# A state-space block on eight cores: feature stores spread over steps, taps moved to VectorE, x1 in one operation, one image half kept in its bank, sums over states in 64x64 blocks

**Profile.** How to read it: one execution, slowest core, us unless ns; L and a number is a source line. 1 busy time by engine, 2 the same in 40 slices (tenths; PEclk the granted TensorE clock), 3 DMA queues, 4 the chain that set the end, 5 groups by cost and what they waited for, 6 DMA issues and landing times. The chain is left out here.

```text
span 553.9 us, 8788 instructions; the slowest of 8 cores (543.6 to 553.9 us)
## 1 busy us (share of the span) xinstructions
PE 460.6 (83%) x3320; PEld 217.2 (39%) x3320; DVE 424.5 (77%) x419; ACT 298.5 (54%) x565; POOL 346.8 (63%) x228
## 2 busy tenths in 40 slices
PE   5898797989987865899767555998599999998996
PEld 4332121222221211354111111342267777886884
DVE  2373999999999999999999999899534347543651
ACT  1388696586464574755577433245135518762473
POOL 4435999949996899999789999997110043000400
PEclk9799899999998999999989999899879999999999
DMA  6602974745775885685966578793060000000000
GB/s 149 165 3 55 235 186 116 188 112 143 184 193 137 192 201 151 153 215 150 216 160 150 151 180 195 179 241 96 1 238 1 1 2 2 1 1 1 2 2 15
DMA packets 22298, 65.99 MB, mean 119 GB/s; under 512 B 5088, under 2 KB 7200, under 8 KB 22000
## 3 DMA queue, kind: packets, MB, share of 16 engines
q1 hardware_dynamic: 21232, 63.78, 45.9%
q0 software_dynamic: 768, 1.57, 1.6%
q10 hardware_dynamic: 256, 0.08, 0.1%
HBM read 63.91 MB, written 1.51 MB: 118 GB/s over the span
## 5 line engine op out<-in xcount | busy, mean ns | idle before, releaser
L1066 POOL TENSOR_TENSOR m_dBx<-m_dtx,m_brep 128x1024 f32<-128x1024 f32 x95 | 223.8, 2380 | 23.1 <-DVE m_hst L1195 15.2
L825 ACT ACTIVATE m_dA<-m_dt,m_aneg 128x512 f32<-128x512 f32 x180 | 119.2, 684 | 127.6 <-DVE m_hst L1199 97.7
L508 PE MATMUL m_crep<-m_bcs,m_pickf 64*64 64x512 f32 x712 | 98.1, 624 | 55.7 <-DVE m_hst L1175 55.7
L1199 DVE TENSOR_TENSOR_SCAN m_hst<-m_dA,m_dBx 128x1024 f32<-128x1024 f32 x60 | 136.9, 2282 | 1.8 <-POOL m_dBx L1066 1.4
L564 PE MATMUL m_acc<-m_hst,ident 64*64 64x512 f32 (+1 forms) x768 | 106.6, 612 | 4.1 <-DVE m_hst L1175 2.2
L1175 DVE TENSOR_TENSOR m_hst<-m_hst,m_crep 128x1024 f32<-128x1024 f32 x86 | 103.1, 1199 | 5.5 <-PE m_crep L508 4.9
L1745 POOL COPY t_xw<-t_xnp 97x100 f32<-97x100 f32 (+2 forms) x66 | 15.9, 294 | 101.0 <-DVE t_xnp L1871 101.0
L508 PEld LDWEIGHTS m_crep<-m_bcs,m_pickf 64*64 64x64 f32 x712 | 19.0, 132 | 122.0 <-DVE m_hst L1175 103.0
L564 PEld LDWEIGHTS m_acc<-m_hst,ident 64*64 64x64 f32 (+1 forms) x768 | 30.5, 136 | 64.4 <-issue 52.7
L1206 DVE TENSOR_TENSOR_SCAN m_hst<-m_dA,m_hst,m_dBx 128x512 f32<-128x512 f32 x30 | 38.5, 1283 | 1.1
L1202 DVE TENSOR_TENSOR_SCAN m_hst<-m_dA,m_dBx 128x512 f32<-128x512 f32 x30 | 36.5, 1218 | 0.2 <-POOL m_dBx L1066 0.2
(11 more groups left out here) (268 smaller groups left out, 713.9 us busy)
## 6 DMA issues: line engine op xcount, KB each, us to landing
m_brep<-bc SPq DMA_DIRECT2D x190, 256.0 KB
m_crow<-bc SPq DMA_DIRECT2D x20, 256.0 KB, 5.7
t_table<-in_table SPq DMA_DIRECT2D x1, 1526.0 KB, 8.2
t_table<-in_table SPq DMA_DIRECT2D x1, 1045.5 KB, 10.4
m_brep<-in_x SPq DMA_DIRECT2D x2, 384.0 KB, 3.9
feat<-m_fe SPq DMA_DIRECT2D x4, 192.0 KB, 2.9
m_hst<-in_w_in SPq DMA_DIRECT2D x1, 672.0 KB
m_cw<-in_convw SPq DMA_DIRECT2D x1, 672.0 KB, 8.2
```

Source lines behind the costliest of these rows:

```text
L508: return pe.matmul(dst[LO * i:LO * i + LO], pickf[rows, at, i:i + 1].broadcast_to([LO, LO]), half(bcs[rows, t, :], h), start=True, stop=True)
L825: nc.scalar.activation(dA_half(q), half(dt[:, i % DT_RING, :], h), ACT.Exp, scale=aneg[:, t, j, s:s + 1]).then_inc(dA_done, 1)
L1066: pool.tensor_tensor(dBx[:, g % B_RING, :], dtx[:, i % DTX_RING, :], brep[:, g % R_RING, :], ALU.mult).then_inc(dBx_done, 1)
L1199: dve.tensor_tensor_scan(out, dA[:, a:a + L], inp, 0.0, ALU.mult, ALU.add).then_inc(scan_done, 1)
```

**Starting point.**

| | before |
|---|---|
| time, median of 3 | 553.29 us (552.51 to 554.41) |
| profiled execution | 555.71 us; its slowest core's span is 553.9 us |
| spans of the 8 cores | 543.6 to 553.9 us |
| VectorE busy | 424.5 us (77%) |
| TensorE busy | 460.6 us (83%) |
| GpSimd busy | 346.8 us (63%) |
| ScalarE busy | 298.5 us (54%) |
| mean granted TensorE clock, slowest core | 0.968 |
| TensorE clock in 40 slices, in tenths | 9799899999998999999989999899879999999999 |

**Task.**

```python
xh = silu(causal_conv(xh, 4 taps) + cb)            # per branch, 192 channels, 1024 tokens
dt = softplus(dt_proj(dbl[..., :12]) + dtb)
def step(s, inp):                                  # 16 states
    s = s * exp(dt * A) + (dt * x) * B
    return s, sum over states of s * C
y = (ys + xh * D) * silu(z)
out = y @ out_proj.T
# kernel terms: xn = (x - mean) * rstd, gate = sigmoid(mean of the 4 branches' out)
# x1 = gate * xn + x                               # input of the attention layers
```

**Change tried.** The convolution's second half of tile 2 is done by VectorE from PSUM instead of by GpSimd from scaled copies of ScalarE. VectorE also takes two first-tile operations from GpSimd. The four feature stores go out at steps 58, 60, 62 and 64, each behind the load of B, instead of together at 62. The ten GpSimd products keep their number (26 becomes 34, 46 becomes 45), and step 93's sum is now deferred. No replicate is doubled and every sum takes 64 rows. One half of the earlier image part stays in its PSUM bank. x1 is (gate + 1/rstd) * xn, which leaves out the mean; the mean is added in the residual of the first attention layer.

```diff
+CV_AT = {at + (LAG if n else 1): n for at, (n, taps) in CONV_AT.items() if taps[-1] == TAPS - 1}
-FEAT_AT, BACK_AT = 62, {g: kt for kt, g in enumerate([69, 70, 73, 75, 79, 81, 83, 84])}
+FEAT_AT, BACK_AT = {58 + 2 * n: n for n in range(KT // 2)}, {g: kt for kt, g in enumerate([69, 70, 71, 72, 80, 82, 84, 85])}
-POOL_C = [26, 37, 46, 58, 61, 80, 87, 90, 93, 94]
-DEFER = [c for c in POOL_C if c % NS < NS - 1 and c + 1 not in POOL_C and c + 2 < STEPS]
+POOL_C = [34, 37, 45, 58, 61, 80, 87, 90, 93, 94]
+DEFER = [c for c in POOL_C if c % NS < NS - 1 and c + 2 < STEPS]
...
-            sp.wait_ge(dBx_done, STEPS - 1)
-            sp.dma_start(xs, d["x"]).then_inc(x_back, 16)
...
             bias_row(2)
+            bias_row(3)
             for w in range(2):
                 spreads(0, w)
-            pe.wait_ge(wln_done, 3)
+            pe.wait_ge(wln_done, BR)
             turn_tokens(1)
-            pe.wait_ge(lrs_done, 1)
-            bias_row(3)
             center(1)
...
-            keep_warm(3, spare[0])
+            keep_warm(5, spare[0])
             pe.wait_ge(taps_done, 3 * (TAPS - 1))
-            keep_warm(4, spare[0])
+            keep_warm(2, spare[0])
...
+                for _ in range(2 if u == TILES else 1):
+                    for h in range(2):
+                        mm = pe.matmul(z_bank(u)[LO * h:LO * h + LO], w_ln[...], seq[...], start=True, stop=True)
...
-                twice = g - 1 in POOL_C and g not in SIDE
-                for _ in range(2 if twice else 1):
...
-                        rows = slice(0, P) if g + 1 in POOL_C and g + 1 not in SIDE else own
+                        rows, own = slice(LO * b, LO * b + LO), slice(LO * b, LO * b + LO)
                         mm = pe.matmul(half(acc, b)[LO * h:LO * h + LO], ident[rows, own], half(hst[rows, g % H_RING, :], h),
...
-            pe.wait_ge(scan_done, STEPS)
-            pe.wait_ge(pre_done, 2)
-            for h in range(2):
-                pe.matmul(half(img_ps, h)[0:C], ident[0:C, 0:C], half(img, h), start=True, stop=False)
+            pe.wait_ge(scan_done, STEPS - 1)
+            pe.wait_ge(pre_done, 1)
+            pe.matmul(img_ps[0][0:C], ident[0:C, 0:C], img, start=True, stop=False)
             total(STEPS - 1)
...
-            newest_pool(0)
-            newest(0, 1)
-            newest(1, 1)
-            newest_pool(1)
+            newest_pool()
+            for j in range(TILES):
+                newest(j, 1)
...
-            for h in range(2):
-                act.wait_ge(taps_done, 2 * (h + 1) * (TAPS - 1))
-                silu_half(1, h, xh[:, 1, :])
-                act.wait_ge(pool_taps, (h + 1) * (TAPS - 1))
-                silu_half(2, h, xh[:, 2, :])
+            silu_half(1, 0, xh[:, 1, :])
+            act.wait_ge(pool_taps, TAPS - 1)
+            silu_half(2, 0, xh[:, 2, :])
+            act.wait_ge(taps_done, 4 * (TAPS - 1))
+            silu_half(1, 1, xh[:, 1, :])
+            act.wait_ge(w_ld, 16 * 4)
+            take_bc(0, 0, spare[0])
+            act.wait_ge(taps_done, 5 * (TAPS - 1))
+            silu_half(2, 1, xh[:, 2, :])
             nc.scalar.preload_act_table_set(LN_EXP)
-            act.wait_ge(w_ld, 16 * 4)
-            for h in range(2):
-                take_bc(0, h, spare[h])
+            take_bc(0, 1, spare[1])
...
-            for j in range(DVE_TILES):
+            for j in range(TILES):
                 earlier_taps(j, 1)
...
             one_less(0)
-            dve.wait_ge(half_rest, 1)
-            dve.tensor_tensor(half(r_sp, 0), half(e_sp, 0), half(r_sp, 0), ALU.subtract).then_inc(half_rest, 1)
+            lost(0)
             one_less(1)
             ramp(0)
+            lost(1)
             first_dt(0)
             ramp(1)
+            first_dtx(0)
             first_dt(1)
...
-                dve.tensor_tensor(half(xg, h), half(gate, h), half(xn, h), ALU.mult).then_inc(xg_done, 1)
-                dve.wait_ge(xg_done, h + 1)
-                dve.wait_ge(x_back, 16)
-                dve.tensor_tensor(half(x1, h), half(xg, h), half(xs, h), ALU.add).then_inc(x1_done, 1)
+                dve.scalar_tensor_tensor(half(x1, h), half(gate, h), sd[:, :], half(xn, h), ALU.add, ALU.mult).then_inc(x1_done, 1)
...
-                dve.tensor_tensor(x[:, bass.ts(t, P)], x1[:, bass.ts(t, P)], ps_v[0:C, 0:P], ALU.add).then_inc(x2_done, 1)
+                dve.scalar_tensor_tensor(x[:, bass.ts(t, P)], x1[:, bass.ts(t, P)], mean[:, :], ps_v[0:C, 0:P], ALU.add, ALU.add).then_inc(x2_done, 1)
```

More of the change, by code:

```diff
@@ L100 @@
     x1: object
+    mean: object
     bst: object
@@ L153, in mamba @@
         grstd = sb("m_grstd", [C, 1])
+        sd = sb("m_sd", [C, 1])
         idx = sb("m_idx", [P, KT], U32)
@@ L185, in mamba @@
         gat, xr = fe, [crow[0:C, h, :] for h in range(2)]
-        img = fe[0:C].rearrange("c k i o -> c (k i o)")[:, 0:L]
+        img = fe[0:C].rearrange("c k i o -> c (k i o)")[:, 0:HALF]
         e_sp, r_sp = tmp[:, 0, :], tmp[:, 1, :]
         back = cw[:, :, :, :].rearrange("p i t o -> p (i t o)").rearrange("p (k i c) -> p k i c", k=KT, i=2)
-        gate, xg = dtx[0:C, 0, :], dtx[0:C, 1, :]
+        gate = dtx[0:C, 0, :]
         acc = ps("m_acc", [P, L])
@@ L201, in mamba @@
         var_ps = [half(acc, 0), half(acc, 1), half(acc, 1), dA[:, HALF:L]]
-        lnb_ps = [b[0:CB, 0:2 * DI] for b in (*spare, half(crep, 1), half(acc, 0))]
+        lnb_ps = [b[0:CB, 0:2 * DI] for b in (*spare, half(crep, 1), half(crep, 0))]
         plain = [dt[:, 1 + n, :] for n in range(TAPS - 1)]
-        img_ps = dA[:, 0:L]
         x_in = sem("m_x_in")
-        x_back = sem("m_x_back")
         gdev_in = sem("m_gdev_in")
@@ L302, in mamba @@
         gate_done = sem("m_gate_done")
-        xg_done = sem("m_xg_done")
         x1_done = sem("m_x1_done")
@@ L317, in dA_half @@
             return dA[:, (q % DA_RING) * HALF:(q % DA_RING + 1) * HALF]
+        img_ps = [dA_half(FIRST[STEPS - 1] + 2), work]
         def b_loads(g):
@@ L381, in _ @@
                     store_c(1)
[L382 to L386, removed]
                 sp.wait_ge(dBx_done, g - R_RING)
@@ L390, in _ @@
                     load_c(g - 1)
-            sp.wait_ge(dBx_done, STEPS - 1)
-            sp.dma_start(xs, d["x"]).then_inc(x_back, 16)
+                if g in FEAT_AT:
+                    n = FEAT_AT[g]
+                    sp.wait_ge(fe_done, n + 1)
+                    sp.dma_start(d["feat"][2 * n * P:2 * (n + 1) * P].rearrange("(k p) c -> p k c", p=P),
+                                 fe[:, 2 * n:2 * n + 2, :, :].rearrange("p k i c -> p k (i c)")).then_inc(feat_out, 16)
             sp.wait_ge(feat_out, 16 * (KT // 2))
@@ L464, in _ @@
             bias_row(2)
+            bias_row(3)
             for w in range(2):
                 spreads(0, w)
-            pe.wait_ge(wln_done, 3)
+            pe.wait_ge(wln_done, BR)
             turn_tokens(1)
-            pe.wait_ge(lrs_done, 1)
-            bias_row(3)
             center(1)
             pe.wait_ge(pad_set, 2)
-            pe.wait_ge(wln_done, BR)
             pe.wait_ge(tn_done, 1)
@@ L524, in project_z @@
                     pe.wait_ge(z_done, u)
-                for h in range(2):
-                    mm = pe.matmul(z_bank(u)[LO * h:LO * h + LO], w_ln[:, 2 * t + i, DI + LO * j:DI + LO * j + LO],
-                                   seq[:, 2 * t + i, PAD + HALF * h:PAD + HALF * (h + 1)], start=True, stop=True)
+                for _ in range(2 if u == TILES else 1):
+                    for h in range(2):
+                        mm = pe.matmul(z_bank(u)[LO * h:LO * h + LO], w_ln[:, 2 * t + i, DI + LO * j:DI + LO * j + LO],
+                                       seq[:, 2 * t + i, PAD + HALF * h:PAD + HALF * (h + 1)], start=True, stop=True)
                 mm.then_inc(z_mm, 1)
@@ L540, in replicate @@
                     pe.wait_ge(hC_done, dve_products(g))
-                twice = g - 1 in POOL_C and g not in SIDE
-                for _ in range(2 if twice else 1):
-                    for i in range(2):
-                        for h in range(2):
-                            mm = one_hot(s, slice(LO * h, LO * h + LO), i, h, t, half(crep, h))
+                for i in range(2):
+                    for h in range(2):
+                        mm = one_hot(s, slice(LO * h, LO * h + LO), i, h, t, half(crep, h))
                 mm.then_inc(crep_mm, 1)
@@ L561, in total @@
                     for h in range(2):
-                        own = slice(LO * b, LO * b + LO)
-                        rows = slice(0, P) if g + 1 in POOL_C and g + 1 not in SIDE else own
+                        rows, own = slice(LO * b, LO * b + LO), slice(LO * b, LO * b + LO)
                         mm = pe.matmul(half(acc, b)[LO * h:LO * h + LO], ident[rows, own], half(hst[rows, g % H_RING, :], h),
@@ L600, in image, with image_back @@
                 return mm
-            def image_back(h, i, dst):
+            def image_back(h, i, dst, stop):
                 for k in range(KT // 2):
```

(61 more changed lines are left out.)

**Predicted.** The prediction took VectorE to set the pace from 58 to 389 us, with gains only before and behind that stretch. It summed 553.3 - 2.0 - 1.3 - 1.4 = 548.6 us, with a range of 545.5 to 552.0 us.

**Effect.** The kernel now needs 1.1% less time.

The kernel after the change takes 547.26 us (median of 4 runs, 546.01 to 547.39); the kernel before, in the same job, 553.07 us. The ratio is 0.9886 with a 95% interval of 0.9863 to 0.991: 5.8 us faster by the medians.

A forecast was written before the change was run, and what follows sets the result against it.

The forecast's parts named there:

- Nothing for the scans' stretch as a whole: From 58 to 389 us: moved stores, one moved GpSimd product and undoubled TensorE sums win little; counted as nothing.
- Ahead of the scans, -2.0 us: Before the scans: without ScalarE's copies and GpSimd's adds, the table load, SiLUs and following chain move up about 2.0 us.
- At the end, -1.3 us: Around VectorE's last product: deferring step 93's sum removes a 1.09 us wait, one image half is out of the way; -1.3 us.
- x1 in one operation, -1.4 us: Behind the sigmoid: two adds of 0.69 us go, as x1 is one operation per half; -1.4 us.
- The strongest way to the other side: In the scans: less TensorE work lowers its clock, VectorE waits a microsecond more at five to eight steps; 555 us; slower: 0.06.

**Why the prediction was right in the time, and which of its steps were wrong.**

The forecast was 548.6 us, faster; measured were 547.26 us. The main cause of the gain is one that the forecast put at nothing: four stores that no longer hold up the loads behind them in the DMA queue, about half of the 5.8 us. The steps of the reasoning:

- **"Nothing for the scans' stretch as a whole" was wrong.** It looked only at VectorE's waits for TensorE and took the feature stores for harmless, since the trace of the slowest core showed few waits for GpSimd. The stores stood in the same queue as the loads of B. That queue reached them seven steps ahead of the scans, and waited there 6.6 to 9.1 us for features not yet copied; GpSimd then idled 0.7 to 5.4 us for B, VectorE waited up to 2.7 us on five of the eight cores, and the next scan from SBUF took 3.7 to 4.5 us instead of 2.3 beside a GpSimd product. With only the stores spread (and the gathers' steps that go with them), the kernel before took 549.84 us beside 552.73 us (ratio 0.993); with only these put back, the ratio of the kernel after rose from 0.9886 to 0.9942. The five cores that waited were the five slowest (546.6 to 553.9 us), so the time of the slowest core gains more than the stretch does in the mean of the cores (1.7 to 2.1 us). Less the wait ahead of the last product, which the forecast counts at the end, the whole stretch shrank by 1.4 us in the mean (2.50 less 1.15): the stores gave more than that, and new waits took part of it back.
- **Ahead of the scans, -2.0 us was forecast; it was 1.7 us** (24.05 to 22.65 us and 6.26 to 6.00 us, mean of the cores). The mechanism was right in the trace: ScalarE's copies and GpSimd's adds left the chain, worth 0.9 us of this stretch when put back alone, and the last add of dt fell from 1.25 us to 0.69 us. Not foreseen was that ScalarE would stand 2.1 us behind TensorE, for the copy that the new order puts ahead of the last SiLU. In the mean span of the cores the 0.9 us did not show (542.57 us with them put back, 542.53 us without).
- **At the end, -1.3 us for the last replicate and the image half was forecast; the wait of 1.09 us ahead of the last product went, but 0.6 us came back** between that product and the gating. Both reasons given were wrong or incomplete. The credit for the wait went to the order, with the sum of step 93 behind the last replicate; with that order undone and nothing else, no core waits. The replicate no longer doubled, 1.03 us in place of 1.95, is enough, and so is the order. The image half was said to be out of the way; it starts behind a sum that waits for GpSimd, after the last product has ended, and halving it gave 0.2 us where the clock held. What came back is the granted clock: on four of eight cores the image half and the last sum ran at the lower level (0.54 granted over 3.7 us on one of them) and gating came at 3.7 to 4.0 us instead of 2.3.
- **x1 in one operation, -1.4 us, was right**: 8.17 to 6.85 us on seven of the eight cores (8.75 us on one, with the clock at its lower level).

The strongest way to the other side was that undoubled matmuls lower the clock and bring new waits. The clock did fall a little (0.976 to 0.968, mean of the cores), and one core had 6.6 us of waits for replicated rows. With the doubling put back, the part from the first normed tokens to x1 was 0.8 us shorter in one profile, and the mean span over all executions the same (542.47 against 542.53 us). So the price, if there is one, is under 1 us and not the further microsecond at five to eight steps. The Trainium skill, in "TensorE: Matmul & The Clock Gate", section "Part 1: The HAM clock gate", says that activity releases the throttle. The traces agree as to the clock: 0.977 with the doubled work against 0.968 without.

So the sum lacked a term of 1.4 us in the mean of the cores, or some 2 to 3 us in the time of the slowest, and had terms ahead of the scans and at the end that were 0.3 and 0.8 us too large. That these partly cancel is luck. What stays open: moving two GpSimd products from steps 26 and 46 to 34 and 45 gives 1.05 us in the scans' stretch, and the kernel without it took 546.31 us, no slower; the clock's dip at the end took as much, and whether the move causes it wasn't settled. Two new waits for ScalarE's decays, 1.05 us near step 15 and 0.45 us near step 39, are also in the kernel after. The second goes when those products go back. The first has a cause that the trace shows and no run undid: the change also moves a copy of the second turn's convolution (`CV_AT`) ahead of the decays, and ScalarE stands for it until TensorE is done:

```profile
103.52 0.59 ACT L922 COPY m_xh<-m_dA 128x512 f32<-128x512 f32 x1 [3.44 <-PE m_dA L448]
...
104.00 0.70 ACT L819 ACTIVATE m_dA<-m_dt,m_aneg 128x512 f32<-128x512 f32 x1
```

**What to carry to other kernels.**

A DMA queue that runs ahead of the compute reaches an instruction long before its step number says (here seven steps): ask of every wait in it at what moment it is reached, and what stands behind it. Place stores one by one behind the loads, at steps where their data is already made. When the slowest of several cores sets the time, cut all cores at the same events and compare the means; the one core that the page shows may owe its lateness to something else.

**What the runs showed of the hardware.**

- A scan of 128x1024 with its decays in PSUM takes 2.28 us whatever GpSimd does (2.29 at most, in every profile). With the decays in SBUF it takes 2.28 us alone and 2.75 to 5.35 us when it meets GpSimd products, which take 2.37 us by themselves (5.16 and 5.35 us where it met one in part and the next in full). The loss was 1.4 us at step 31 on every core with the product at step 26. It goes both ways: in the kernel before, the product that began during the scan of step 65 took 4.34 to 4.38 us. The section of "SBUF — State Buffer" cited above, in the Trainium skill, has this for operations with two SBUF inputs, and its rule covers what is seen here.
- In a DMA queue an instruction that waits holds all that follow: 9.0 us of wait for two copies, with the loads of B behind it. The Trainium skill, "DMA: Bandwidth & Descriptors", section "Anatomy of one DMA — SWDGE (gpsimd) path", says that the DMA engines do not wait on semaphores: any such wait happens on the issuing sequencer before dispatch. These rows, of SyncE's queue, agree.
- A granted clock of 0.54 over 3.7 us came right behind a stretch in which TensorE was busy 1.52 us of 3.30 us, and cost 0.9 us on a sum of eight records (1.97 against 1.09 us).
